# Top-k expert routing of the last layer: slots look up their nodes and gather their rows, in place of nodes scattering theirs

## The edit

`sel_d`, `tbuf` and both sets of 25 scatters go. Weights and biases of the last networks get buffers that outlive the stage (`Ahead`) and are loaded at the start of `route_topk`. The rows of `xall` get the router weight as column 257 and are stored to DRAM (`xn_d`) by SP in five transfers as soon as the router weights stand. After the search, no node gets a slot number; each slot finds its node: PE turns the marks into running counts for the 50 classes (two kinds of mark by 25 tiles), DVE, after seven operations that make constants on small tiles, marks for each of the 392 slots of a unit the class it falls in (`mark`), PE looks up that class's running counts (`psN`, four fp32 matmuls of 126 columns a unit), and DVE counts how many lie at or below the slot (`note`). The node numbers go to `K.at`, and POOL gathers the rows of a unit with four indirect loads (`pool_chosen`): unit 0 in `route_topk`, units 1 to 3 in `networks`. The rows of `out`, which the results are added to, are gathered by node number as well, in 16 indirect loads after SP's store. `x + xall` is now added in 25 pieces, three in each round of the search. SP's loop of row loads goes.

```diff
+class Ahead:
...
+    def sp_weights(self, sp, b, pair):
+        sp.dma_start(self.w1[b][:], m1.rearrange("(c p) f -> p c f", p=P)).then_inc(self.w_in[b], 16)
+        sp.dma_start(self.w2[b][:], m2.rearrange("(c p) d -> p c d", p=P)).then_inc(self.w_in[b], 16)
...
@@ Final.sp_rows and Final.pool_rows @@
-        sp.wait_ge(self.sorted, 16 * NT)
-        sp.dma_start(self.own, self.K.sel_d.rearrange("(t p) d -> p t d", p=self.rt)).then_inc(self.own_in, 16)
+        sp.wait_ge(self.kept, 16 * NG)
-        for i in range(NT):
-            pool.indirect_dma_start(self.K.sel_d, bass.IndirectOffsetOnAxis(ap=self.K.slot[:, i:i + 1], axis=0),
...
+        for u in range(1, TU):
+            pool_chosen(pool, K, u)
         pool.wait_ge(self.kept, 16 * NG)
-        pool.wait_ge(self.node_ready, 1)
+        for Y in range(self.tiles):
+            pool.indirect_dma_start(self.own[:, Y, :], None, self.out,
+                                    bass.IndirectOffsetOnAxis(ap=K.at[:, Y:Y + 1], axis=0)).then_inc(self.own_in, 16)
         for Y in range(self.tiles):
             pool.wait_ge(self.row_ready, Y + 1)
...
@@ Final.dve_row @@
-            dve.wait_ge(self.own_in, 16)
-            dve.tensor_copy(self.node[:], self.own[:, :, D + 1]).then_inc(self.node_ready, 1)
+            dve.wait_ge(self.own_in, 16 * self.tiles)
...
+def pool_chosen(pool, K, u):
+    for t in range(u * UT, (u + 1) * UT):
+        pool.indirect_dma_start(K.chosen[:, t, :], None, K.xn_d, bass.IndirectOffsetOnAxis(ap=K.at[:, t:t + 1], axis=0)
+                                ).then_inc(K.chosen_in[u], 16)
...
@@ route_topk, sync @@
-                sp.dma_start(K.tbuf_d[h * 2 * UT * TKR:(h + 1) * 2 * UT * TKR, :].rearrange("(t p) d -> p t d", p=TKR), zero[:])
...
+            A.sp_biases(sp, bias1, bias2)
+            A.sp_weights(sp, 0, weights)
+            sp.wait_ge(xn_ready, NT)
+            sp.wait_ge(step, WEIGHTS)
+            for g in range(NG):
+                sp.dma_start(K.xn_d[g * UN * RT:(g + 1) * UN * RT, :].rearrange("(t p) d -> p t d", p=RT),
+                             xall[:, g * UN:(g + 1) * UN, :]).then_inc(rows_kept, 16)
@@ route_topk, gpsimd @@
-            pool.wait_ge(placing, 1)
-            for i in range(NT):
-                pool.indirect_dma_start(K.tbuf_d, bass.IndirectOffsetOnAxis(ap=place[:, i:i + 1], axis=0), xall[:, i, :], None,
-            pool.wait_ge(placed, 16 * NT)
+            pool.wait_ge(rows_kept, 16 * NG)
+            pool.wait_ge(noted, 1)
+            pool_chosen(pool, K, 0)
@@ route_topk, vector @@
+            also(dve.tensor_copy(slotf, slot_i[:]))
...
+                    for i in range(3 * rounds, 3 * rounds + 3):
+                        add(i)
...
-            dve.tensor_copy(place[:], late[:]).then_inc(placing, 1)
-            dve.tensor_copy(K.slot[:], late[:])
-            dve.tensor_tensor(K.xw[:, :, 0:D], K.x[:], xall[:], ALU.add)
+            dve.tensor_copy(tot[:], psB[0:C, 0:1]).then_inc(tot_kept, 1)
+            dve.wait_ge(based, 1)
+            then(dve.tensor_tensor(begin[:], less[:], psA[0:C, RT:RT + 1].to_broadcast([C, TU]), ALU.add))
+            also(dve.tensor_scalar(end[:], begin[:], tot[:, 0:1], None, ALU.add))
+            then(dve.tensor_scalar(ranks[:, 0:RT], psA[0:C, 0:RT], begin[:, 0:1], None, ALU.add))
+            def mark(u):
+                then(dve.tensor_scalar(past[u % 2], slotf, begin[:, u:u + 1], None, ALU.is_ge))
+                dve.scalar_tensor_tensor(out=hit[u % 2], in0=slotf, scalar=end[:, u:u + 1], in1=past[u % 2],
+                                         op0=ALU.is_lt, op1=ALU.mult).then_inc(slots_hit, 1)
+            def note(u):
+                dve.wait_ge(looked, u + 1)
+                then(dve.tensor_tensor(before[u % 2][:], seen[:, :, 0:RT],
+                                       own[:, mine].unsqueeze(2).to_broadcast([TKR, UT, RT]), ALU.is_le))
+                then(dve.tensor_reduce(row_no[u % 2][:], before[u % 2][:], AX_X, ALU.add))
+                dve.tensor_tensor(K.at[:, mine], row_no[u % 2][:], seen[:, :, RT], ALU.add).then_inc(noted, 1)
+                then(dve.tensor_tensor(node[:, mine], row_no[u % 2][:], seen[:, :, RT], ALU.add))
+                also(dve.tensor_tensor(K.to[:, mine], node[:, mine], gone[:, mine], ALU.add))
+            mark(0)
+            for u in range(TU):
+                if u + 1 < TU:
+                    mark(u + 1)
+                note(u)
@@ route_topk, tensor @@
+            pe.matmul(psB[0:C, 0:1], flat, K.ones[0:RT, 0:1], start=True, stop=True).then_inc(totalled, 1)
+            pe.matmul(psA[0:C, 0:RT], flat, K.tri[0:RT, 0:RT], start=True, stop=False)
+            pe.matmul(psA[0:C, 0:RT], flat, K.ident[0:RT, 0:RT], start=False, stop=True)
+            pe.matmul(psA[0:C, RT:RT + 1], K.tri[0:C, 0:C], tot[:], start=True, stop=True).then_inc(based, 1)
+            for u in range(TU):
+                pe.wait_ge(slots_hit, u + 1)
...
+                for t in range(UT):
+                    m = pe.matmul(psN[u % 2][0:TKR, t * (RT + 1):(t + 1) * (RT + 1)], hit[u % 2][:, t * TKR:(t + 1) * TKR],
+                                  ranks[:], start=True, stop=True)
+                m.then_inc(looked, 1)
```

More of the change, by code:

```diff
@@ L2235, in networks @@
         nw = 1 if shared else 2
-        w1 = [sb(f"w1{b}", [P, KC, FF]) for b in range(nw)]
-        w2 = [sb(f"w2{b}", [P, FC, D]) for b in range(nw)]
-        b1r = sb("b1r", [nb * FC, P])
+        A = ahead if ahead is not None else Ahead(K, s, sb, sem, nw, nb, rt)
+        w1, w2, b1r, b2, w_in, b_in = A.w1, A.w2, A.b1r, A.b2, A.w_in, A.b_in
         b1 = sb("b1", [P, nb * FC])
-        b2 = sb("b2", [rt, nb * D])
-        rows = [sb(f"rows{b}", [rt, MT, D]) for b in range(2)]
+        if final:
+            rows = [K.chosen[:, e * MT:(e + 1) * MT, :] for e in range(units)]
+        else:
+            rows = [sb(f"rows{b}", [rt, MT, D]) for b in range(2)]
         rowt = [sb(f"rowt{b}", [P, KC, UR]) for b in range(2)]
@@ L2253, in networks @@
         bu_ready = sem("bu_ready")
-        rows_in = [sem(f"rows_in{b}") for b in range(2)]
+        rows_in = K.chosen_in if final else [sem(f"rows_in{b}") for b in range(2)]
         turned = sem("turned")
@@ L2284, in load_weights @@
             def load_weights(e, p):
[L2285 to L2294, removed]
+                A.sp_weights(sp, p, weights if shared else weights(e))
+            if ahead is None:
+                A.sp_biases(sp, bias1, bias2)
+            if not final:
+                load_rows(0, 0)
+            if ahead is None:
+                load_weights(0, 0)
+            if not final:
+                load_rows(1, 1)
+            if ahead is None and not shared:
                 load_weights(1, 1)
@@ L2303, in turn @@
                     e = it * 2 + p
-                    if more:
+                    if more and not final:
                         sp.wait_ge(turned, KC * (e + 1))
                         load_rows(e + 2, p)
-                    for t in range(0 if final else MT):
+                    for t in range(MT):
                         Y = e * MT + t
@@ L2312, in turn @@
                         load_weights(e + 2, p)
-            with sp.Fori(0, units // 2 - 1) as it:
-                turn(it, True)
-            turn(units // 2 - 1, False)
-            for b in range(0 if final else 2):
-                sp.wait_ge(y_out[b], 16 * units * MT // 2)
+            if not final:
+                with sp.Fori(0, units // 2 - 1) as it:
+                    turn(it, True)
+                turn(units // 2 - 1, False)
+                for b in range(2):
+                    sp.wait_ge(y_out[b], 16 * units * MT // 2)
         @block.gpsimd
@@ L3365, in route_topk @@
         sel = sb("sel", SEL)
-        carry = sb("carry", SEL)
-        tot = sb("tot", SEL)
-        run = sb("run", SEL)
-        pref = sb("pref", SEL)
-        more = sb("more", [RT, 1])
-        part = sb("part", SEL)
-        late = sb("late", [RT, NT])
-        place = sb("place", [RT, NT], I32)
+        C = 2 * NT
+        US = UT * TKR
+        tot = sb("tot", [C, 1])
+        begin = sb("begin", [C, TU])
+        end = sb("end", [C, TU])
+        less = sb("less", [C, TU])
+        upper = sb("upper", [C, 1])
+        ranks = sb("ranks", [C, RT + 1])
+        slot_i = sb("slot_i", [C, US], I32)
+        half0, half1 = (p[0:C].rearrange("p u d -> p (u d)") for p in prod)
+        slotf, past = half0[:, 0:US], [half0[:, US:2 * US], half0[:, 2 * US:3 * US]]
+        hit = [half1[:, 0:US], half1[:, US:2 * US]]
+        own = sb("own", [TKR, TU * UT])
+        gone = sb("gone", [TKR, TU * UT])
+        before = [sb(f"before{b}", [TKR, UT, RT]) for b in range(2)]
+        row_no = [sb(f"row_no{b}", [TKR, UT]) for b in range(2)]
+        node = sb("node", [TKR, TU * UT])
         psC = ps("psC")
@@ L3376, in route_topk @@
         psB = ps("psB")
+        psN = [ps(f"psN{b}") for b in range(2)]
         w_in = sem("w_in")
```

144 lines of the change are left out of this document (73 added, 71 removed).

## The program it belongs to

```python
xn = _layernorm(x)                       # 3125 x 256, x is the residual stream
weights = xn @ wr + br                   # one router weight for each node
_, idx = jax.lax.top_k(weights, k)       # k = 1562, of which the first kk = 1561 count
sel = xn[idx[:kk]]
h = gelu(sel @ w1 + b1)                  # 256 -> 1024
y = (h @ w2 + b2) * weights[idx[:kk]]    # 1024 -> 256
out = (xn + x);  out[idx[:kk]] += y      # in fp32
```

## The kernel as it stood

| | us |
|---|---|
| median of three runs (lowest, highest) | 3264.52 (3240.11, 3266.28) |
| the profiled execution | 3248.31 |
| its span, first to last instruction | 3246.5 |
| busy in the span: PE / PEld / DVE / POOL / ACT | 2569.1 / 1878.8 / 2240.7 / 1481.0 / 1281.5 |
| mean granted TensorE clock | 0.914 of 2.4 GHz |
| `route_topk`, first issue to the next stage's first issue | 3001.51 to 3109.18 |
| `networks`, first issue to the end of the span | 3109.18 to 3246.5 |

### One profiled run, no edit

How to read it: one execution, slowest core, us unless ns; L and a number is a source line. 1 busy time by engine, 2 the same in 40 slices (tenths; PEclk the granted TensorE clock), 3 DMA queues, 4 the chain that set the end, 5 groups by cost and what they waited for, 6 DMA issues and landing times. The chain is left out here.

```text
span 3246.5 us, 62543 instructions
## 1 busy us (share of the span) xinstructions
PE 2569.1 (79%) x18415; PEld 1878.8 (58%) x18415; DVE 2240.7 (69%) x4051; ACT 1281.5 (39%) x2934; POOL 1481.0 (46%) x1363
## 2 busy tenths in 40 slices
PE   0894888888888889888736498958999999977048
PEld 0442555555555555555535255646999999975035
DVE  8543778787777788878647376667887887836601
ACT  0341545554555455545502111136554554543011
POOL 4684777777776677777442325034000000024251
PEclk9996999999999999999967598978899999988579
DMA  6226888888888888888522423210000000011140
GB/s 160 66 80 179 239 248 246 250 248 249 243 250 238 244 243 248 249 247 247 158 55 79 129 86 96 77 49 16 16 11 11 12 12 11 11 47 42 30 138 21
DMA packets 252156, 428.60 MB, mean 132 GB/s; under 512 B 58711, under 2 KB 162496, under 8 KB 251875
## 3 DMA queue, kind: packets, MB, share of 16 engines
q0 software_dynamic: 91920, 235.61, 25.7%
q1 hardware_dynamic: 128512, 159.36, 17.0%
q10 hardware_dynamic: 31568, 31.62, 3.2%
HBM read 508.04 MB, written 155.53 MB: 204 GB/s over the span
## 5 line engine op out<-in xcount | busy, mean ns | idle before, releaser
L1104 POOL DMA_INDIRECT edge_kv<-scratch_kv,edge_idx x784 | 898.8, 1146 | 394.6 <-issue 196.4
L1459 PE MATMUL edge_ps_o<-edge_vals,edge_onehot 128*128 128x264 f32 x1568 | 442.8, 405 | 48.5 <-ACT edge_rows L1318 38.4
L1129 DVE TENSOR_TENSOR edge_prod<-edge_ps_q,edge_kv 128x512 f32<-128x512 f32 x392 | 253.7, 686 | 286.7 <-PE edge_ps_q L1374 198.0
L1318 ACT ACTIVATE edge_rows<-edge_ps_o 128x264 f32<-128x264 f32 x784 | 287.6, 392 | 393.3 <-PE edge_ps_o L1459 318.1
L2916 PE MATMUL msg_ps_o<-all_fp,msg_at 125*123 125x256 bf16 x3375 | 432.6, 277 | 5.6 <-issue 3.5
L1459 PEld LDWEIGHTS edge_ps_o<-edge_vals,edge_onehot 128*128 128x128 f32 x1568 | 264.0, 191 | 211.4 <-ACT edge_rows L1318 126.8
L2916 PEld LDWEIGHTS msg_ps_o<-all_fp,msg_at 125*123 125x123 bf16 x3375 | 371.8, 137 | 9.8 <-issue 4.0
L1238 ACT ACTIVATE edge_hid<-edge_ps_h,edge_b 128x512 f32<-128x512 f32 x392 | 248.2, 684 | 186.9 <-PE edge_ps_h L1343 72.5
L1374 PE MATMUL edge_ps_q<-edge_qw,edge_slots 128*128 128x256 bf16 x2352 | 304.8, 281 | 5.7 <-DMA edge_qw<-scratch_qc 4.0
L2941 POOL TENSOR_TENSOR msg_x<-msg_x,msg_b 125x256 f32<-125x256 f32 x25 | 31.6, 1264 | 579.1 <-PE msg_ps_n L2892 579.1
L1374 PEld LDWEIGHTS edge_ps_q<-edge_qw,edge_slots 128*128 128x128 bf16 x2352 | 220.9, 100 | 122.3 <-issue 88.7
(11 more groups left out here) (535 smaller groups left out, 4372.7 us busy)
## 6 DMA issues: line engine op xcount, KB each, us to landing
edge_qw<-scratch_qc SPq DMA_DIRECT2D x980, 192.0 KB
scratch_part<-edge_rows ACTq DMA_DIRECT2D x196, 396.0 KB
scratch_part<-edge_rows ACTq DMA_DIRECT2D x196, 132.0 KB
edge_ef<-in_edge_t_dram SPq DMA_DIRECT2D x98, 256.0 KB
edge_sgb<-scratch_seg SPq DMA_DIRECT2D x98, 256.0 KB
ffn_w<-in_L_ffn_w_dram SPq DMA_DIRECT2D x18, 1024.0 KB, 8.3
edge_kv<-scratch_kv,edge_idx POOLq DMA_INDIRECT x784
scratch_kv<-tab_kvrow SPq DMA_DIRECT2D x25, 250.0 KB
```

The costliest lines, as they stand in the source:

```text
L1104: pool.indirect_dma_start(kv[p][:, t, :], None, K.kv_d, bass.IndirectOffsetOnAxis(ap=idx[p][:, t:t + 1], axis=0)).then_inc(rows_in[p][q], 16)
L1129: dve.tensor_tensor(prod[:, 2 * h:2 * h + 2, :], ps_q[h][:].rearrange("e (t d) -> e t d", t=2), kv[pp][:, s * QT + 2 * h:s * QT + 2 * h + ...
L1318: act.activation(rows[q % 2][:, t, :], ps_o[t % 2][:, 0:RW], ACT.Copy).then_inc(row_ready, 1)
L1459: pe.matmul(ps_o[t % 2][:, 0:RW], onehot[q % 2][:, t, :], vals[q % 2][:, t, :], start=True, stop=True).then_inc(out_done, 1)
```

## Measured

Change in run time: -1.3%.

The changed kernel takes 3213.06 us (median of four; 3202.90 to 3215.70), the kernel before, beside it, 3257.24 (3240.11 to 3266.28): ratio 0.9869, 95% interval [0.9837, 0.9900]. Forecast were 3207, between 3187 and 3235.

The account below looks back on a forecast made before the run. Bound by a serial chain in the last 245 us: scatters, then row and weight loads. First H (H0) 40.3 us sooner plus 7.8 in the networks, 48.1 off 3254.8, gives 3207; range 3187 to 3235.

Parts of the forecast that it names:

- Before the marks: Search up to the marks: 3.9 us longer, 1.4 from small operations before the router weights and 2.5 from additions in eight rounds.
- Marks to nodes: From the marks: unit 0's node numbers stand 7.8 us later, and DVE is through 8.9 after that.
- The store: SP's store of `xall`: 32 us plus 2 to land; rival that it binds: 3212 to 3222 us, chance 0.17.
- A shorter store gains nothing, since DVE then binds: Barrier before the networks: DVE's end at 3077.8, not the store, would bind if the store were shorter than forecast.
- Five engines' worth: Store of `xall`: priced like the earlier stores of `out`, 4.6 engines' worth; 625 packets on each of 5 engines.
- The change of stage: From the choice of rows to the networks: 0.9 us, taken from an earlier stage change without a transfer to wait for.
- In the networks: After the first H: 7.8 us off, from PE's 5.7 us idle and the slow T and Y beside it.
- All this costs nothing by the sum: POOL's queue in the networks: rows of `out` there at 3142, needed at 3150.4, 8 us of cover, so no cost.
- the stretch 3208 to 3217.6: Late in the networks: PE works 6.03 of 9.6 us, ACT late unexplained; kept in the sum, may change by 3.6.
- Rows of `out`: Rival in unit 2 of the networks: rows late behind SP's store, DVE and PE wait; 3212 to 3225 us, chance 0.1.
- Slower by the store: Rival at the barrier: a store of 81 us or more makes the kernel slower; 3274 us at 100, chance 0.04.
- held up by DVE's marks: Rival in the choice of rows: DVE's marks and POOL's gathers hold each other up, 2 us or 3211; chance 0.05.

Follow-up runs that it names:

- e4: Changed kernel with the 25 additions taken out of the search rounds and made as one behind unit 0's note; tail 206.6 us against 201.9.
- e1: Changed kernel with the stores of normalised rows and of `out` each in pieces of 112 and 13 partitions; tail 210.8 us against 201.9, ratio to before 0.9858.
- e8: Changed kernel, first store in two pieces, own gathers, gathers of units 1 to 3 and finished-row scatters paced by waits; tail 191.4 us against 201.9, ratio to before 0.9844.
- e5: Changed kernel with x joined to each scratch row, stored in two pieces, and no own gathers; tail 206.3 us against 201.9, ratio to before 0.9887.
- e3: Changed kernel with the networks' first weights and biases issued at the networks' start, as before the change; tail 212.2 us against 201.9.
- e2: Changed kernel without the 16 gathers of rows of `out`, results added to normalised rows instead; first H to end 116.6 us against 122.1, tail 196.4.
- e7: Changed kernel with the store of normalised rows made twice and POOL's gathers waiting for both; tail 231.4 us against 201.9.
- e6: Changed kernel with POOL waiting after each four own gathers until they land; first H to end 115.6 us against 122.1, tail 195.4.
- e10: Changed kernel with the 16 own gathers in two runs of eight and a wait for landing between; first H to end 121.2 us, tail 200.9.

## Review

### Why the prediction was right, and where it was not

The time lies 6 us above the forecast, well inside a range 48 us wide; the tail, 5.0 us off, says more. Of its 43.1 us, 33.6 lie between the marks and the networks' first issue, 10.0 between that issue and the first H, and 2.4 behind it; the part before the marks gives back 2.9.

**Before the marks**: 2.9 us where 3.9 were forecast. A round's comparison and reduction start 1.47 apart, 0.26 more than before; eight of these are 2.1, and e4 prices the additions at 1.9 (forecast 2.5).

**Marks to nodes**: 7.9 until unit 0's node numbers stand and 15.8 to DVE's end, against 7.8 and 16.7 (7.8 + 8.9).

**The store**: 33.3 us with landing, forecast 34. It lands 1.7 us after the nodes instead of 2.1. "A shorter store gains nothing, since DVE then binds" was wrong by 1.3 us (e1), as the barrier waits longer for POOL than for DVE. Five engines' worth was the right reading of the earlier trace rows; e1 shows it by the share, 32.7% against 96.3%. The Trainium skill, page "DMA: Bandwidth & Descriptors", section "Why a DMA increments its semaphore by 16 and not by 1", has a transfer run on the largest number up to 16 that divides the slowest dimension of both its sides. Here that is the partitions, so 16 engines for 112 and 5 for 125, 31% of 16; both shares agree.

**The change of stage**: this term failed in size. 0.9 was taken from a stage whose POOL had long been idle; here it is 2.6. POOL's last gather is issued at 3083.51, and the trace has POOL pass the barrier 2.0 us later, at 3085.49. In e8, where its last gather is issued 1.8 us before DVE's last note is over, the same step takes 1.2. So a stage that ends with such a gather pays about 2 us from its issue. What POOL waits for there may be the landing, though no instruction of the stage asks for it: in eleven of the twelve changed kernels' traces it passes 0.25 us after the last increment recorded for that gather, also in e5, where the longer rows land 2.5 us after the issue and POOL passes at 2.7 (in e4 DVE comes last). Before, POOL had already waited for its scatters to land, and its drain took 2.09 us all the same; the 5.0 us from 3104.2 to 3109.18 held the landing and this.

Together: H0 came 40.7 us sooner, against 40.3, with errors of -2.0 and +1.7 that cancel, so its closeness is luck. e3 shows that 9.7 of these hang on the early weights.

**In the networks** the prediction failed. Forecast were 7.8 us off, measured 2.4. The idle time and the cold passes that it named went, to the size. The failed step is "All this costs nothing by the sum", said of POOL's 28 transfers beside PE: I had asked only whether their rows come in time. They do: issued by 3139.4, needed after 3160.34, when the first Y of unit 2 begins. What they cost is the hole, 20.1 - 13.9 = 6.2 us, by a way that no rival had; without them (e2) the networks take 116.6, and 124.5 - 7.8 is 116.7, though smaller differences cancel in that. The sign was in the trace of before: the stretch 3208 to 3217.6, in which PE worked 6.03 of 9.6 us and ACT was late for no named reason, lies beside POOL's run of 12 scatters of finished rows. I left it in the sum as unexplained. With the scatters paced, and the gathers too, that H takes 11.4 us (e8) where it takes 13.5 to 18.3 otherwise.

**Rivals**: the store came nearest: it bound POOL and, through POOL's gathers, the barrier, by 1.3 us. Rows of `out` were not late. Slower by the store: e7 puts the point at some 76 us, where 81 was forecast. No gather was held up by DVE's marks; in e1, where they run earlier, the first took 0.3 us longer.

### What to carry to other kernels

When work moves onto a queue of indirect transfers beside PE, ask not only whether the rows come in time but how long the queue runs without a pause, and look for consumers that start late with no cause in the profile; a few waits for landing that make it pause are a cheap cure (e6, e8). A plain store gains from a cut that puts most of its partitions in a piece that divides by 16 (e1: 33.3 to 15.2 us), but look at what then starts sooner: in e1 the tail grew by 8.9 us. An effect of 40 us that the whole time shows through a spread of 30 is read far better from the stage's own start.

### What was not expected of the hardware

- Sixteen gathers of 98 rows of 1 KB, issued every 1.27 us, delay PE's increments, so that DVE takes finished tiles up 4 to 14 us late, and cost 5 to 14 us of PE's time (e7, e1); eight in a row cost none (e10).
- A barrier behind POOL's indirect gathers lets POOL through 2.0 to 2.7 us after the last one's issue, 0.25 us after its landing, though nothing in the stage waits for their data (after, e5); behind scatters that had landed, POOL's drain still took 2.09 us (before).
- Stores into parts of a 2052-byte row cost 132 ns a packet, whole rows of 1028 bytes 61 (e5, e1).
